# Oldest block first: another order of work within a turn of the pipelined edge stages

### Which function is being tuned?

```python
x = _layernorm(x + _L0_gnn_ref(x, edge_index, W1, b1, W2, b2))        # two GCN convolutions, relu between
x = _layernorm(x + _L1_gnn_ref(x, edge_attr_64, src, dst, W_full, ...)) # gated messages, two batch norms, softplus
x = _layernorm(x + _L2_gnn_ref(x, edge_index, W, b, gamma, beta))     # (x + agg) @ W, batch norm, relu
x = _layernorm(x + _L3_gnn_ref(x, edge_index, edge_weight, ...))      # two weighted GCN layers, sigmoid
```

### Which lines change?

`in_turn` sorts the list of an engine by lag, largest first. Python's sort keeps the order of equal lags. Every engine's list in the seven stages is sorted this way.

```diff
 def in_turn(eng, P, stages):
     groups, rest = P.chunks // 4, P.chunks % 4
+    stages = sorted(stages, key=lambda pair: -pair[0])
```

### Where does the old version spend its time?

The page is one execution under the profiler, slowest core; times in us unless marked ns, Lnnn a source line. Parts: engine busy times, 40 slices in busy tenths (PEclk is TensorE's granted clock), DMA queues, the critical chain, the costliest instruction groups (busy, mean ns, idle before and its releaser), DMA issues. The chain is left out here.

```text
span 5325.9 us, 35772 instructions
## 1 busy us (share of the span) xinstructions
PE 2990.3 (56%) x7394; PEld 1223.2 (23%) x7394; DVE 2575.0 (48%) x3913; ACT 2299.6 (43%) x3786; POOL 2587.1 (49%) x2014
## 2 busy tenths in 40 slices
PE   4996012222795546601677754457775568787443
PEld 1221001111222223300222212223332223333121
DVE  2332013322235634488566656743555755555674
ACT  2664000000462211145799893046662246766332
POOL 4777778888685058700288100006850048600287
PEclk9998555555896567755799876678997789898555
DMA  4553023343457767675544446865227832211563
GB/s 130 129 129 80 2 56 98 99 104 100 142 164 191 211 177 193 170 192 165 177 131 129 122 126 184 247 208 149 52 58 178 235 110 67 51 62 49 147 162 86
DMA packets 432672, 700.83 MB, mean 132 GB/s; under 512 B 139541, under 2 KB 360150, under 8 KB 432203
## 3 DMA queue, kind: packets, MB, share of 16 engines
q1 hardware_dynamic: 342856, 669.56, 43.7%
q0 software_dynamic: 89600, 28.96, 4.9%
HBM read 462.17 MB, written 265.66 MB: 137 GB/s over the span
## 5 line engine op out<-in xcount | busy, mean ns | idle before, releaser
L808 POOL DMA_INDIRECT ring<-tab,idx_slot x1000 | 1325.1, 1325 | 1979.5 <-issue 1752.0
L869 PE MATMUL bank<-bufs,mats 128*128 128x500 f32 (+1 forms) x1850 | 853.1, 689 | 355.0 <-DVE bufs L1662 188.8
L869 PE MATMUL bank<-bufs,C 128*128 128x500 f32 x950 | 659.6, 835 | 577.0 <-DVE bufs L1662 576.8
L1662 DVE TENSOR_TENSOR bufs<-bufs 128x500 f32<-128x500 f32 x975 | 645.2, 678 | 363.6 <-DMA bufs<-rows 206.3
L869 PE MATMUL bank<-bufs,J 128*128 128x500 f32 x1250 | 613.2, 630 | 45.4 <-ACT bufs L1179 45.4
L1607 DVE SCALAR_TENSOR_TENSOR bufs<-bank,cols,bufs 128x500 f32<-128x500 f32 x350 | 258.4, 738 | 643.5 <-ACT bufs L1187 643.2
L852 PE MATMUL bank<-ident,ring 125*128 125x125 f32 x600 | 141.4, 384 | 693.3 <-DMA rows<-in_x,idx_dst 503.5
L1185 ACT ACTIVATE bufs<-bank,cols 128x500 f32<-128x500 f32 x625 | 416.0, 666 | 153.7 <-PE bank L869 153.6
L869 PEld LDWEIGHTS bank<-bufs,mats 128*128 128x128 f32 (+1 forms) x1850 | 285.4, 210 | 828.3 <-issue 547.2
L836 POOL DMA_INDIRECT out<-rows_out,idx_last x200 | 245.0, 1225 | 437.1 <-DMA bufs<-rows 376.5
L869 PEld LDWEIGHTS bank<-bufs,C 128*128 128x128 f32 x950 | 221.7, 261 | 920.8 <-issue 811.0
(11 more groups left out here) (168 smaller groups left out, 3747.7 us busy)
## 6 DMA issues: line engine op xcount, KB each, us to landing
bufs<-x SPq DMA_DIRECT2D x325, 250.0 KB
x<-bufs SPq DMA_DIRECT2D x300, 250.0 KB
bufs<-rows SPq DMA_DIRECT2D x200, 375.0 KB
bufs<-rows SPq DMA_DIRECT2D x100, 500.0 KB
ring<-zero SPq DMA_DIRECT2D x125, 250.0 KB
tab<-rows_out SPq DMA_DIRECT2D x125, 250.0 KB
bufs<-in_xt SPq DMA_DIRECT2D x100, 250.0 KB
out<-rows_out SPq DMA_DIRECT2D x100, 250.0 KB
```

The source lines that it names most:

```text
L808: po.indirect_dma_start(dst[:, 2 * (t % 4) + t // 4, :], None, source, bass.IndirectOffsetOnAxis(ap=index(t), axis=0), bounds_check=bound, ...
L869: return mm(dst, w, v, start=True, stop=True)
L1662: return v.tensor_tensor(out, a, b, op)
```

### What were the times without the change?

| stage | stretch | us | PE | DVE | ACT | POOL | PEclk | DMA share |
|---|---|---|---|---|---|---|---|---|
| e0 | 729 to 1365 | 636 | 147.85 | 186.69 | 46.55 | 492.49 | 0.58 | 0.36 |
| e1 | 1540 to 1925 | 385 | 218.65 | 195.54 | 113.08 | 127.58 | 0.65 | 0.70 |
| e2 | 1925 to 2280 | 355 | 204.31 | 153.24 | 46.34 | 265.81 | 0.74 | 0.68 |
| e3 | 2280 to 2490 | 210 | 0.00 | 193.47 | 92.92 | 0.00 | 0.50 | 0.68 |
| e5 | 3265 to 3510 | 245 | 107.81 | 194.04 | 18.07 | 0.00 | 0.63 | 0.85 |
| e7 | 4030 to 4320 | 290 | 167.05 | 198.72 | 76.11 | 3.26 | 0.77 | 0.80 |
| e8 | 5000 to 5326 | 326 | 143.41 | 199.27 | 101.53 | 244.98 | 0.51 | 0.55 |

### What was predicted before the run?

Five of seven edge stages were taken to be bound by a round trip through VectorE, bare in each of 25 turns. The terms 90 + 65 + 90 + 50 + 20 = +315 us on 5340 gave 5655 us, range 5560 to 5750.

### What happened to the run time?

Slower: a run takes 4.0% more time than it did.

The changed kernel took 5557.15 us (median of 4 runs, 5554.2 to 5561.46) against 5341.06 us (5338.19 to 5356.25) for the kernel before on the same chip: a ratio of 1.0399 with a 95% interval of 1.0378 to 1.042, so 216 us slower. VectorE was busy for 2575.0 us before and for 2573.0 us now, ScalarE for 2299.6 and 2298.1. TensorE's matmuls, 7394 on both pages, took 3040.6 us instead of 2990.3, at a mean granted clock of 0.735 instead of 0.752; most of that lies in e2 (204.31 us before, 225.79 now, in stretches cut by hand) and e0 (147.85 and 160.30), which hardly got longer. In e5 and e8 it was busy as long as before (107.81 and 107.82 us, 143.41 and 143.13). So the loss is not work but waits.

What follows compares the result with a forecast made beforehand.

Steps and rivals of the forecast that it cites:

- e2: Edge stage paced by GpSimd's gather, 13.4 us a block; transpose, sums, matmuls in series come to about 14: +20 us.
- e0: Edge stage paced by gathers, 25 us a block, in which the chain fits: 0.
- e5: Edge stage of add-up, matmul, eviction and masks: a turn becomes about 12.3 us instead of 8.7, +90 us.
- e8: Edge stage; transpose comes behind `rows`, `y` and `var`: turn about 14.4 us where the scatter set 12.3, +50 us.
- e1: Edge stage from C matmul to exponential, sums and output: about 13.7 us instead of 11.1, +65 us; load waits vanish.
- e7: Edge stage; the older block's `h` stands behind `hid` and `rows`: about 14 us for 10.4, +90 us.
- e3: Edge stage paced by VectorE, which still finds its inputs ready: 0.
- strongest objection: Loops paced by late loads and gathers hide the round trips, buffers free earlier: about 5320 us; faster 3%, within half a per cent 3%.

### Why the sign was right and the size was not

The forecast was 5655 us, between 5560 and 5750, from a sum of +315 us; measured were 5557.15 us, +216. The direction was right, the sum was too large by about half, and the time lies 3 us below the range.

The main cause stands: VectorE works through its list in order and halts at the first thing that isn't there. With the newest block first, it handed a block's sums to TensorE and then had a whole block of sums to do, in which TensorE and ScalarE finished; with the oldest first it asks for the result at once, and the round trip is paid in every one of 25 turns. In the edge stage with two matmuls and a mask (e5) it now waits 4.54 us a turn, in the first stage with a layer norm (e1) 6.54 us, in the third layer's stage (e7) 5.49 us. Four runs show it. With VectorE's lists alone sorted the kernel took 5540.13 us, and e5 was as long as with the full change (290.1 and 289.8 us); so was e1 (327.1 and 327.3 us between its first and last output, 252.0 before). With VectorE's lists put back and TensorE's and ScalarE's sorted, in all stages but the last, the kernel took 5449.97 us, and e5 fell to 228.9 us, near its 217.2 before. With one of the two matmuls taken out of e5's round trip the turn got 1.65 us shorter on the new order, and on the old order the same edit changed nothing (ratio 1.0005).

VectorE's order isn't the only one that can do this. With its lists put back, e1's turn was still 13.28 us, beside 13.65 with the full change: TensorE, oldest first, waited for an output that VectorE makes only after its sums. And e7 was 302.3 us long there, between 255.3 before and 324.9.

The Trainium skill, on its page "PSUM — Partial Sum Buffer", section "Engine vs sequencer instructions", says that the queues of ScalarE, VectorE and GpSimd are strictly first in, first out. By that an engine doesn't pass over a waiting instruction to the next block, and the trace agrees: with VectorE's lists alone sorted, the next block of e5 had been transposed a turn earlier, and yet VectorE stood 111.4 us in front of the masks before it began that block.

Point by point, forecast beside measured, by stage:

- e1, +65 us: measured +62.6 from the end of e0 to the start of e2. That the two are so close is partly luck. The round trip was read as 6.4 us, VectorE waits 6.54, and the turn after, forecast as 13.7 us, was 327.3 / 24 = 13.64. But the turn before, put at 11.1, was 252.0 / 24 = 10.50, as the first turns are shorter than those in the middle (10.81 and 11.25 us around the block that was read). So e1 itself lost 75 us, and 12.8 us came back on the ways into and out of it. Of the 92.5 us of waiting for loads 10.0 were left, nearly all gone as forecast.
- e5, +90 us: measured +72.6. The turn after was put at 12.3 us and is 289.8 / 24 = 12.08. The turn before was put at 8.7 and was 217.2 / 24 = 9.05. The source of the 8.7 isn't given; 217.2 / 25 makes it, but 25 blocks have 24 turns from the first to the last, and the two turns around the block that was read took 8.99 and 9.97 us.
- e7, +90 us: measured +69.6, for the same reason on both ends. The turn before was 10.64 us, not 10.4; the turn after is 13.54, not 14. The 14 is more than its own terms: TensorE's two matmul groups `hid` (3.4 us) and `rows` (0.8) in front of the awaited one, `h`, and VectorE's 8.3 us make 12.5, and 13.5 with the 1.00 us of `h` itself that they leave out. The turn before differs from run to run: in the run that edited only e5 on the old order e7 spanned 275.0 us, 11.46 a turn.
- e8, +50 us: measured +34.0. The cause was the one named, the transpose that now stands behind the variance matmul: VectorE waits 101.7 us for it. But the transposes come 13.84 us apart, not 14.4 (before some 12.3, as forecast). What stands in front of the transpose (three matmul groups, `rows`, `y` and `var`, and ScalarE's square) had been put at 5.9 us end to end; in the trace they take 5.7, from 5359.72 to 5365.40. Which term held the rest of the excess, the forecast doesn't show. Of the 34.0 us, 28.4 are GpSimd's waits for the rows that ScalarE evicts, and 12.6 are longer scatters (257.6 us busy instead of 245.0), a cost that was not in the sum and whose reason stays open; 7.0 us of gaps between scatters went (53.6 instead of 60.6).
- e2, +20 us: measured +4.5. Transpose, sums and matmuls in series were put at about 14 us a block, against the gather's 13.4; that alone makes 0.6 x 25 = 15 us, not 20. The chain came out at 13.65 us a turn in the middle of the stage (2178.34 to 2191.99), 325.5 / 24 = 13.56 on average.
- e0 and e3, 0: measured +1.3 and +3.8.
- Left out: filling and draining. The first scatter of e8 came 42.4 us after its first load instead of 50.4; that an older block now leaves before a newer one begins is the likely reason, not a tested one. The seven differences sum to 248.4 us, the two traces differ by 5553.4 - 5325.9 = 227.5, so the stretches between the stages gave back some 21. (The profiled run of before was faster than its median, so that the medians are 216 apart.)

The step that failed is thus the size of four terms, e5, e7, e8 and e2, not the main mechanism: together they were forecast 69 us too large ((90 - 72.6) + (90 - 69.6) + (50 - 34.0) + (20 - 4.5)). In e1 the turn before was misread too, by 0.6 us, which the shorter ways into and out of it hid. Filling and draining, put at nothing, gave back some 21 more, and the two medians are 11 us closer than the two traces.

The strongest objection, that loads and gathers pace these stages and would hide the round trip, was right for e0 and nearly for e2, where the new chain is hardly longer than the gather's pace. In e1, e5 and e7 it was right only for as much as the waits for transfers came to; the round trips were longer.

### What carries over to other kernels?

Where engines pass a block round in turns, don't read a list's order as priority: count, for every hand-over, how much other work the asking engine has between giving and asking. Oldest first with a lag of one turn left VectorE no work of its own in between, and 4.5 to 6.5 us of waiting a turn; e3, whose lists have work in between, got 3.8 us longer in all. One more turn of lag should help too, but no run tried it. And read the turn before from the whole stage (first to last event, over the number of turns, one less than the blocks), not from one block: in e1 the turns around one block took 10.81 and 11.25 us, and the stage's 24 turns 10.50 on average.

### What did the runs show of the hardware that was not expected?

In e2 the cost of a low clock moved with the order, from the transposes to the matmuls. In the kernel before, the eight transposes came first in TensorE's turn, behind 4.10 us of idling; they took 1.07 and 1.04 us for four each at a granted clock of 0.50 of full speed, the lower of its two levels (1.2 GHz), and the twelve matmuls behind them 7.08 us. With the order changed the matmuls come first, behind 4.59 us of idling, and take 8.21 us; the transposes follow at a granted clock of 1.00 (2.4 GHz) and take 0.59 us for four. The rows of the kernel before and, below, of the kernel after, from the timeline and the windows (start:end, us, then busy us and instructions of TensorE's matmuls and weight loads, VectorE, ScalarE and GpSimd, the granted clock, the DMA share and GB/s):

```profile
2107.40 1.07 PE L852 MATMUL bank<-ident,ring 125*128 125x125 f32 x4 [4.10 <-issue]
2108.26 1.04 PE L852 MATMUL bank<-ident,rows 125*128 125x125 f32 x4
2109.09 7.08 PE L865 MATMUL bank<-bufs,mats 128*128 128x500 f32 x12
...
2107.40:2109.09 1.69, 1.69 (x8) 1.69 (x9) 0.00 (x0) 0.00 (x0) 1.39 (x2) 0.50 0.38 77
```

```profile
2178.34 8.21 PE L866 MATMUL bank<-bufs,mats 128*128 128x500 f32 x12 [4.59 <-DVE carry L1734]
2186.39 0.59 PE L853 MATMUL bank<-ident,ring 125*128 125x125 f32 x4
2186.82 0.59 PE L853 MATMUL bank<-ident,rows 125*128 125x125 f32 x4
...
2178.34:2182.50 4.16, 4.16 (x5) 1.82 (x6) 1.73 (x3) 0.00 (x0) 3.55 (x3) 0.50 0.48 102
2186.39:2187.41 1.02, 1.02 (x9) 0.78 (x7) 0.00 (x0) 0.76 (x2) 1.02 (x1) 1.00 0.56 140
```

So the transposes got cheaper by about 1 us a turn, but the turn's work on TensorE did not: from its first start to its last end it took 8.77 us in these rows before and 9.07 us after, and over the stage TensorE was busy for 204.31 and 225.79 us. The matmuls took 5.76 to 7.36 us in the blocks before and 8.21 us in most of those after. What comes first behind the idle time pays for it. The Trainium skill, on its page "TensorE: Matmul & The Clock Gate", section "What's actually happening", says that half rate (1.2 GHz) is TensorE's default and that activity lifts it to 2.4 GHz. The trace agrees: 0.50 in the matmuls' first 4.16 us, 1.00 in the transposes behind them.

A stage paced by transfers also varies by itself. In the run that edited only e5 on the old order, e7, which is untouched there, spanned 275.0 us instead of 255.3, with 76.9 us of waiting for loads on VectorE instead of 57.4. The loss of a single such stage is therefore known to some 20 us, while stages paced by the round trip came out alike to a microsecond (e7 324.9 us with the full change and 325.1 with e5 edited on top of it, e5 289.8 with the full change and 290.1 with VectorE's lists alone sorted).
